# An adaLN block in fp32 split products: way of the fourth batch's h, order in the second batch, and the last output

**Profile.** One profiled execution on the slowest core, in us unless ns is written; L12 is line 12 of the kernel. 1 busy time (PEld: TensorE's weight loads), 2 busy tenths in 40 slices (PEclk: granted clock), 3 DMA queues, 4 the chain that ended last, 5 costly groups with the idle time before them and its releaser, 6 DMA issues.

```text
span 645.8 us, 14256 instructions
## 1 busy us (share of the span) xinstructions
PE 638.3 (99%) x5117; PEld 620.0 (96%) x5117; DVE 529.4 (82%) x944; ACT 297.1 (46%) x684; POOL 305.5 (47%) x263
## 2 busy tenths in 40 slices
PE   9999999999999999999999999999999999999997
PEld 6789999999999999999999999999999999999997
DVE  6798889788788888879788788888879888587465
ACT  6766644353534535354353534435354353533222
POOL 5685854444445444354454444444445444434320
PEclk9999999999999999999999999999999999999999
DMA  8454023242312424132242313324132142213100
GB/s 324 158 153 132 2 66 99 74 123 69 86 57 70 111 73 119 37 87 73 73 122 73 92 46 73 106 73 122 38 99 57 57 106 57 61 31 73 43 24 19
DMA packets 48703, 54.26 MB, mean 84 GB/s; under 512 B 5568, under 2 KB 29952, under 8 KB 48672
## 3 DMA queue, kind: packets, MB, share of 16 engines
q1 hardware_dynamic: 48672, 53.88, 29.1%
HBM read 39.34 MB, written 14.52 MB: 83 GB/s over the span
## 4 chain that ended last, share of the span: by engine, by line
PE 92%; DVE 4%; POOL 2%; issue 1%; ACT 1%; DVEq 0%; ACTq 0%; POOLq 0%
PE bank L1494 17%; PE bank L1495 17%; PE bank L1496 17%; PE bank L1519 9%; PE bank L1520 9%; PE bank L1521 9%; PE bank L1597 3%; PE bank L1599 3%; PE bank L1598 3%; POOL a_lo L551 1%; PE bank L1714 1%; PE bank L1709 1%; PE bank L1719 1%; PE bank L1628 1%; POOL w_lo L345 1%
## 5 line engine op out<-in xcount | busy, mean ns | idle before, releaser
L551 POOL TENSOR_TENSOR a_lo<-act,a_hi 128x512 fp32r<-128x512 f32 x123 | 165.0, 1342 | 230.4 <-ACT a_hi L725 226.6
L725 ACT ACTIVATE a_hi<-act 128x512 fp32r<-128x512 f32 x127 | 80.1, 631 | 214.5 <-DVE act L1055 214.5
L1494 PE MATMUL bank<-yT_hi,w_hi 128*128 128x256 f32 x512 | 143.7, 281 | 1.5 <-DVE yT_lo L1195 1.1
L1495 PE MATMUL bank<-h2T_lo,w_hi 128*128 128x256 f32 x512 | 143.4, 280 | 0.0
L1496 PE MATMUL bank<-h2T_hi,w_lo 128*128 128x256 f32 x512 | 143.1, 280 | 0.0
L1494 PE MATMUL bank<-h2T_hi,w_hi 128*128 128x256 f32 x512 | 143.0, 279 | 0.0
L1495 PE MATMUL bank<-yT_lo,w_hi 128*128 128x256 f32 x512 | 143.0, 279 | 0.0
L1496 PE MATMUL bank<-yT_hi,w_lo 128*128 128x256 f32 x512 | 142.8, 279 | 0.0
L1519 PE MATMUL bank<-w_hi,a_hi 128*128 128x256 f32 x496 | 139.4, 281 | 0.3 <-POOL a_lo L551 0.2
L1520 PE MATMUL bank<-w_lo,a_hi 128*128 128x256 f32 x496 | 139.5, 281 | 0.0
L1521 PE MATMUL bank<-w_hi,a_lo 128*128 128x256 f32 x496 | 139.4, 281 | 0.0
(11 more groups left out here) (161 smaller groups left out, 1078.7 us busy)
## 6 DMA issues: line engine op xcount, KB each, us to landing
rows<-mod_rows SPq DMA_DIRECT2D x30, 256.0 KB, 3.8
stage<-weights SPq DMA_DIRECT2D x27, 256.0 KB, 5.0
h_blocks_dram<-stage SPq DMA_DIRECT2D x104, 64.0 KB, 1.9
stage<-h_blocks_dram SPq DMA_DIRECT2D x26, 256.0 KB, 3.2
hx<-x SPq DMA_DIRECT2D x16, 256.0 KB, 4.0
x_again<-x SPq DMA_DIRECT2D x16, 256.0 KB, 3.8
out<-x SPq DMA_DIRECT2D x15, 256.0 KB, 2.1
y_blocks_dram<-stage SPq DMA_DIRECT2D x52, 64.0 KB, 1.8
```

Of the source, the lines that this page charges most:

```text
L551: pool.tensor_tensor(a_lo[:, s, :], act[:, s % NACT, :], a_hi[:, s, :].bitcast(F32), ALU.subtract).then_inc(alo_ready, 1)
L725: se.activation(a_hi[:, s, :], act[:, s % NACT, :], ACT.Copy).then_inc(ahi_ready, 1)
L1494: pe.matmul(out, w_hi[:, c:c + P], hi, start=k == 0, stop=False)
L1495: pe.matmul(out, w_hi[:, c:c + P], lo, start=False, stop=False)
```

**Old kernel.**

| what | value |
|---|---|
| time, median of 3 runs | 647.92 us (647.79 to 648.69) |
| the profiled execution, time | 647.52 us |
| its span | 645.8 us |
| PE busy (matmul) | 638.3 us, 99% |
| DVE busy | 529.4 us, 82% |
| ACT busy | 297.1 us, 46% |
| POOL busy | 305.5 us, 47% |
| idle of PE in the first 130 us that the waits view lists | 1.4 + 1.1 + 0.9 + 0.4 + 0.2 + 0.2 us |
| granted clock | 1.0 |

**Task.**

```python
mod = (_silu(L0_c) @ L0_wmod).reshape(16, 6, 1, -1)
sa, ca, ga, sb, cb, gb = (mod[:, k] for k in range(6))
ga, gb = (sign(g) * maximum(abs(g), 0.25) for g in (ga, gb))   # (2*(g>=0)-1)
h = _layernorm(x) * (1 + ca) + sa
# mixer, a residual inside it
q, k, v = split(_rms(h) @ w_qkv.T, 3); q, k = _rms(q), _rms(k)
w = exp(k)
y = sigmoid(q) * cumsum(w * v) / (cumsum(w) + 1e-06)
u, g = split(y @ w_swiglu.T, 2)
x = x + ga * (h + (u * silu(g)) @ w_out.T)
h = _layernorm(x) * (1 + cb) + sb
x = x + gb * ((silu(h @ w_gate.T) * (h @ w_up.T)) @ w_down.T)
```

**Change tried.** Three places. The fourth batch's h (index 3) is turned by a block transpose on VectorE, stored to DRAM and loaded back, as the batches after it are, in place of four transposes on TensorE; its high and low part are then made by ScalarE and GpSimd, and the counts of the later ones move by one. In the second batch ScalarE does one of the q/k squares ahead of yT_hi and the exponential ahead of the first tanh, VectorE makes the low part of y between the two halves of the third batch's layer norm (split in two functions), and the small operations on the mean square of that batch go from VectorE to ScalarE. At the end VectorE multiplies both tiles by the gate, GpSimd adds the first tile and SP stores it, VectorE adds the second and ScalarE's queue stores it.

```diff
--- before.py
+++ after.py
@@ -303,6 +303,7 @@
         d_half = sem("d_half")
         gd_half = sem("gd_half")
         out_half = sem("out_half")
+        out_last = sem("out_last")
 
         def by_feat(b):
             return b[:, :].rearrange("p (f t) -> p f t", f=KD)
@@ -410,11 +411,11 @@
 
             def put_h(b):
 
-                sp.wait_ge(h_blocks, b - 3)
+                sp.wait_ge(h_blocks, b - 2)
                 put(h_blk, h_dram, h_put)
 
             def get_h(b):
-                sp.wait_ge(h_put, 16 * QUADS * (b - 3))
+                sp.wait_ge(h_put, 16 * QUADS * (b - 2))
                 get(h_feat, h_dram, h_got)
 
             def put_h2(b):
@@ -519,6 +520,9 @@
             load_rows2(1)
             sp.wait_ge(h_done, TPB * 4)
             load_rows1(4)
+            put_h(3)
+            sp.wait_ge(wplo_ready, lo_count(NCH - 8, True))
+            get_h(3)
             sp.wait_ge(x1_ready, 2)
             mixer_rows(2)
             load_x(at(5))
@@ -532,9 +536,8 @@
             store(at(NBATCH - 2))
             load_gb(NBATCH - 1)
             B = at(NBATCH - 1)
-            for t in range(TPB):
-                sp.wait_ge(out_half, t + 1)
-                sp.dma_start(out_bat[B[0]][:, t, :], x1[:, B[2], t, :]).then_inc(out_stored[B[2]], 16)
+            sp.wait_ge(out_half, 1)
+            sp.dma_start(out_bat[B[0]][:, 0, :], x1[:, B[2], 0, :]).then_inc(out_stored[B[2]], 16)
             for k in range(2):
                 sp.wait_ge(out_stored[k], 16 * (NBATCH // 2 + k))
 
@@ -687,6 +690,7 @@
             low(g_step(0, 1), 1)
             split(24, 25)
             low(g_step(0, 2), 2)
+            hT_lo_back(3)
             split(26)
             low(g_step(0, 3), 3)
             ln2_scale(1)
@@ -704,6 +708,9 @@
                     ln2_scale(b)
                 if s < LAST:
                     low(g_step(b - 1, s), s)
+            pool.wait_ge(gd_half, 1)
+            o = x1[:, b % 2, 0, :]
+            pool.tensor_tensor(o, x_again[:, 0, :], o, ALU.add).then_inc(out_half, 1)
 
 
         @block.scalar
@@ -826,13 +833,14 @@
                     se.wait_ge(v_out, t + 1)
                     se.activation(ww_parts[t][0], tok[:, 0, t, D:3 * D], ACT.Copy).then_inc(ready, 1)
 
-            def rms_prep_second():
-
-                se.wait_ge(hsq_ready, 2 * TPB)
-                se.activation(ms[:, 1, :], hsq[:, 1, :], ACT.Copy, scale=1.0 / D, bias=EPS_RMS).then_inc(ms_ready, 1)
-                se.wait_ge(ms_ready, 2)
+            def rms_prep(B):
+
+                b, p = B[0], B[2]
+                se.wait_ge(hsq_ready, TPB * (b + 1))
+                se.activation(ms[:, p, :], hsq[:, p, :], ACT.Copy, scale=1.0 / D, bias=EPS_RMS).then_inc(ms_ready, 1)
+                se.wait_ge(ms_ready, b + 1)
                 for s, f in enumerate((4 * EPS_RMS, EPS_RMS)):
-                    se.activation(ems[:, 1, :, s], ms[:, 1, :], ACT.Copy, scale=f).then_inc(ems_ready, 1)
+                    se.activation(ems[:, p, :, s], ms[:, p, :], ACT.Copy, scale=f).then_inc(ems_ready, 1)
 
             def yT_hi_first():
 
@@ -872,7 +880,7 @@
 
             def hT_hi_back(b):
 
-                se.wait_ge(h_got, 16 * (b - 3))
+                se.wait_ge(h_got, 16 * (b - 2))
                 high_back(hT_hi, h_feat, hThi_ready)
 
             def h2T_hi_back(b):
@@ -942,17 +950,19 @@
             tanh_q_first()
             h_squares(at(1), [1])
             kv_first()
-            rms_prep_second()
+            rms_prep(at(1))
             rows_part(1)
             qk_part(at(1), 0, 0)
             split(7)
+            qk_squares(at(1), 1, 1, (0,))
             yT_hi_first()
             v_out_part(at(1), 0, 0)
-            qk_part(at(1), 1, 1)
+            qk_squares(at(1), 1, 1, (1,))
+            qk_out_part(at(1), 1, 1)
             v_out_part(at(1), 1, 1)
             split(8)
+            exp_part(at(1))
             tanh_s(0, 0)
-            exp_part(at(1))
             split(9)
             gate_out_part()
             ww_hi_part(at(1))
@@ -971,6 +981,7 @@
             split(16)
             yT_hi_part(at(1))
             h_squares(at(2))
+            rms_prep(at(2))
             b = 1
             tanh_s(b, 0)
             split(17)
@@ -995,7 +1006,6 @@
             high(s_step(b, 3), 3)
             split(21)
             tanh_g(0, 0)
-            hT_hi_part(at(3))
             split(22)
             high(g_step(0, 0), 0)
             tanh_g(0, 1)
@@ -1005,6 +1015,7 @@
             split(24)
             yT_hi_part(at(2))
             split(25)
+            hT_hi_back(3)
             high(g_step(0, 2), 2)
             tanh_g(0, 3)
             split(26)
@@ -1034,6 +1045,9 @@
             for k in range(2):
                 se.wait_ge(a_last, k + 1)
                 se.activation(a_hi[:, LAST, half(k)], act[:, LAST % NACT, half(k)], ACT.Copy).then_inc(ahi_last, 1)
+            B = at(b)
+            se.wait_ge(out_last, 1)
+            se.dma_start(out_bat[b][:, 1, :], x1[:, B[2], 1, :]).then_inc(out_stored[B[2]], 16)
 
 
         @block.vector
@@ -1089,8 +1103,7 @@
                 ln1_bn(B)
                 ln1_var(B)
 
-            def ln1_h(B, rows=None):
-
+            def ln1_scaled(B, rows=None):
                 b = B[0]
                 h = hx[:, B[4], :, :]
                 if rows is None:
@@ -1101,6 +1114,10 @@
                 for t in range(TPB):
                     ve.scalar_tensor_tensor(out=h[:, t, :], in0=h[:, t, :], scalar=mv1[:, t, 0:1],
                                             in1=rows[:, D:2 * D], op0=ALU.subtract, op1=ALU.mult).then_inc(h_part, 1)
+
+            def ln1_shifted(B, rows=rows1):
+                b = B[0]
+                h = hx[:, B[4], :, :]
                 ve.wait_ge(rstd1_ready, b + 1)
                 if isinstance(b, int) and b < 2:
                     ve.wait_ge(rep_ready, 2 * b + 2)
@@ -1108,6 +1125,11 @@
                     ve.wait_ge(h_part, TPB * b + t + 1)
                     ve.scalar_tensor_tensor(out=h[:, t, :], in0=h[:, t, :], scalar=rstd1[:, t:t + 1],
                                             in1=rows[:, 0:D], op0=ALU.mult, op1=ALU.add).then_inc(h_done, 1)
+
+            def ln1_h(B, rows=None):
+
+                ln1_scaled(B, rows)
+                ln1_shifted(B, rows1 if rows is None else rows)
 
             def blocks(blk, src, ready):
 
@@ -1401,13 +1423,13 @@
             rec_part(at(1), 1)
             gated_s(0, 3)
             y_part(at(1))
-            ln1_h(at(2))
+            ln1_scaled(at(2))
             yT_lo_part(at(1))
+            ln1_shifted(at(2))
             b = 1
             x1_part(at(0), acc_d)
             gated_s(b, 0)
             hT_lo_part(at(2))
-            rms_prep(at(2))
             ln2_stats(at(0))
             ln2_scaled(at(0))
             gated_s(b, 1)
@@ -1422,10 +1444,11 @@
             ww_lo_part(at(2))
             gated_s(b, 3)
             cum_part(at(2))
+            ve.wait_ge(wplo_ready, lo_count(NCH - 9, True))
+            h_to_blocks(at(3))
             rec_part(at(2), 0)
             gated_g(0, 0)
             rec_part(at(2), 1)
-            hT_lo_part(at(3))
             y_part(at(2))
             gated_g(0, 1)
             x1_part(at(1), acc_o)
@@ -1476,13 +1499,17 @@
                 ve.tensor_tensor(a_lo[:, LAST, half(k)], act[:, LAST % NACT, half(k)],
                                  a_hi[:, LAST, half(k)].bitcast(F32), ALU.subtract).then_inc(alo_last, 1)
             ve.wait_ge(gb_loaded, 16 * NBATCH)
-            for t, acc in enumerate((acc_d, acc_o)):
-                ve.wait_ge(d_half, t + 1)
-                o = x1[:, b % 2, t, :]
-                ve.scalar_tensor_tensor(out=acc[:, half(0)], in0=acc[:, half(0)], scalar=1.0, in1=gb_out[:, :],
-                                        op0=ALU.mult, op1=ALU.mult).then_inc(gd_half, 1)
-                ve.wait_ge(gd_half, t + 1)
-                ve.tensor_tensor(o, acc[:, half(0)], o, ALU.add).then_inc(out_half, 1)
+
+            ve.wait_ge(d_half, 1)
+            ve.wait_ge(x1_ready, NBATCH)
+            ve.scalar_tensor_tensor(out=x_again[:, 0, :], in0=acc_d[:, half(0)], scalar=1.0, in1=gb_out[:, :],
+                                    op0=ALU.mult, op1=ALU.mult).then_inc(gd_half, 1)
+            ve.wait_ge(d_half, 2)
+            ve.scalar_tensor_tensor(out=acc_o[:, half(0)], in0=acc_o[:, half(0)], scalar=1.0, in1=gb_out[:, :],
+                                    op0=ALU.mult, op1=ALU.mult).then_inc(gd_half, 1)
+            ve.wait_ge(gd_half, 2)
+            o = x1[:, b % 2, 1, :]
+            ve.tensor_tensor(o, acc_o[:, half(0)], o, ALU.add).then_inc(out_last, 1)
 
 
         @block.tensor
@@ -1765,7 +1792,6 @@
             T(at(2))
             O(b, 2)
             G(0, 0)
-            A(at(3))
             G(0, 1)
             O(b, 3)
             G(0, 2)
```

**Outcome.** New time over old: 1.0024, so close to no change.

| | time, us (median of 10) | ratio to the kernel before, 95% interval |
|---|---|---|
| before, beside it | 648.09 | |
| changed kernel | 649.74 (649.33 to 650.34) | 1.0024 (1.0016 to 1.0032) |

The account below looks back on a forecast made before the run. TensorE, busy 99% of the span, was taken to bound the kernel. Gains of 1.0 + 0.5 + 0.25 = 1.75 us from 647.92 gave 646.2 us, range 645.3 to 647.4.

Parts of the forecast that it names:

- The loop has no TensorE waits to swallow it but one of 0.3 us at its start: Loop: the 1.75 us gained ahead of it would be kept, with only one 0.3 us wait to swallow any.
- GpSimd gets one more subtraction of about 1.3 us near 85 us, where it was idle: Fourth batch's low part of h: the extra GpSimd work falls into idle time and adds nothing to the sum.
- GpSimd dragging VectorE's chain: Before the loop's first running sum: extra GpSimd work causes a new wait of some 3 us, 649.3 us; slower 0.06.
- The closed waits of the second batch: Second batch, new exponential order: waits of 0.58 and 0.20 us and a 0.37 us gap close; 1.15 together, counted 1.0.
- The four transposes: Fourth batch: its transposes leave TensorE, saving 0.44 us, with the change of operands about 0.5 us.
- The end: Last output: the add at 643.18 us starts about 0.2 us earlier, other tile's store on another queue; counted 0.25 us.

Follow-up runs that it names:

- both losses mended: Changed kernel with thirty spent instructions ahead of ScalarE's loop and the fourth batch's low part made later on GpSimd: 647.25 us beside 648.36, ratio 0.9982.

**Why the prediction was wrong.**

The prediction was 646.2 us, 1.75 us faster; the kernel took 649.74 us, 1.65 us slower than 648.09 (interval 1.0 to 2.1).

**Main cause: at the return of its loop ScalarE now waits while instructions are fetched.** The change puts four instructions more ahead of ScalarE's loop and one more into its body (152 and 250 before, 156 and 251 after, counted in the built programs). After it ScalarE stands idle 2.11 and 2.05 us at the two returns of the loop. Nine packets of instructions move between 225 and 475 us where there were none, and the passes that took 154.32 and 154.24 us take 155.10 and 154.89. The kernel before, with nothing but five instructions put ahead of that loop that wait for a semaphore long past its value, took 650.04 us for 648.12, with two such idle stretches (4.3 us in all, for 4.2 in the changed kernel) and 25 packets as well. The changed kernel with thirty such instructions took 647.80 us for 649.74, with no such idle and 16 packets; the kernel before with thirty took 648.37 for 648.36. With 152, 182 and 186 instructions ahead of the loop there is no idle at its returns, with 156 and 157 there is. By the medians it costs 1.9 us, by the traces 1.4 us in the changed kernel; with it gone no loss is left against the kernel before (ratio 0.9998, 0.9988 to 1.0007). That the idle time is the fetch itself is read from the packets, which come with it and go with it.

The Trainium skill, "Runtime: NRT & Kernel Launch", section "Instruction fetch mechanics", says that most engines hold instructions in two blocks of 256 each, and that a taken branch to a target outside them stops for a DMA fetch. The traces agree in kind: five instructions brought the idle and the packets, and thirty took them away. Which instruction stands at which edge of a block no run here shows. By that page a body of some 275 (250 as built, and the 24 reads of an accumulator that each pass of the trace shows as rows of their own) fits two blocks from most starting places and not from about the last 18 of the 256 in a block; this is an estimate, from the page's sizes.

**"The loop has no TensorE waits to swallow it but one of 0.3 us at its start": the step that failed.** It looked only for waits that could swallow a gain made earlier, and took the loop to keep its time, so that a loss in it stands in no term of the sum. The text of the loop was almost unchanged, the place of its code was not: the two returns cost 0.78 and 0.65 us in the trace, and TensorE waits 0.30 and 0.27 us at the running sums after them, where it did not wait before.

**"GpSimd gets one more subtraction of about 1.3 us near 85 us, where it was idle": failed too.** It stands in the sum at nothing. In the kernel before, GpSimd was idle from 85.7 to 88.6 us, but the subtraction was put ahead of the last weight split, which moved behind it. The two ran from 84.05 to 86.77 us, over VectorE's two operations that read two operands from SBUF, and these took 3.02 us for 1.99. (In the batch ahead, with no such subtraction beside them, two such operations take 0.88 us.) TensorE then waited 1.43 us at 92.65 us. With the subtraction put behind the weight split and those two operations they took 2.00 us, the wait 0.41 us, and the kernel 648.77 us for 649.74. The Trainium skill, "SBUF — State Buffer", section "SBUF: two separate sides", states that a VectorE operation with two SBUF inputs and a GpSimd operation that reads SBUF lock each other out, one waiting for the whole of the other. The trace agrees: the pair ends 0.28 us behind GpSimd's second operation, and is 1.03 us longer for 1.3 us more of GpSimd work. The prediction named GpSimd dragging VectorE's chain as one way to be slower, by a new wait of some 3 us, 649.3 us in all, with a chance of 0.06. The mechanism was there, at 1.43 us, half of that price. That 649.3 us lies near the measured 649.74 is luck: without the loop's idle, which no way of the prediction has, that wait left the kernel at 647.80 us.

**The closed waits of the second batch, counted 1.0 us: the size was right, in part by luck.** It is 1.06 us in the trace: 39.59 us before and 38.53 us after, from the first mixer step of the first batch to the third batch's running sum. The exponential started 0.58 us earlier, where about 0.8 us was reckoned. The wait of 0.58 us at the running sum fell to 0.28, the one of 0.20 us for a_lo stayed at 0.22, and only the gap of 0.37 us went as a whole. These three give 0.65 us of the 1.15 reckoned; the other 0.41 us came from gaps of TensorE that the list of waits does not have.

**The four transposes, counted 0.5 us: 0.41 us, but not kept.** Without them TensorE is ahead of VectorE, and it then waits for it: with the GpSimd work moved away a wait of 0.41 us stays at 91.75 us, as large as the gain. That this wait is the gain given back was not tested by itself.

**The end, counted 0.25 us: mis-sized.** The last add starts 0.16 us earlier against the last matmul, but the span ends only 0.05 us earlier against it. ScalarE's queue issues its store 0.04 us after that add has ended. With both stores on SP's queue the kernel took 649.50 us for 649.74, within the noise.

**The account, from the traces.** The second batch gave 1.06 us and the transposes 0.41. The new wait at 92.65 us took back 1.43, and the two returns of the loop 1.43: together 1.39 us slower. From the first q, k, v matmul to the last matmul, which leaves the start and the end out, the profiled executions take 630.65 us before and 632.05 us after, 1.40 us slower. With both losses mended it is 629.64 us, 1.01 us under the kernel before, and the medians say 647.25 for 648.36, 1.1 us faster.

**What stays open is the size of the fetches.** The medians give 1.94 us in the changed kernel and 1.92 us in the kernel before with five instructions, the passes of the traces 1.43 and 1.24. The count from first to last matmul sides with the passes: 632.05 less 630.67 us with thirty instructions is 1.38 in the changed kernel, and 631.95 less 630.75 is 1.20 in the kernel before. So nothing else behind the start costs time. The medians are known to about 0.6 us to each side, and the start moved by 1.4 us between executions; which of the two makes the other 0.5 us the runs do not tell.

**What to carry to other kernels.**

A change ahead of a loop moves the loop's code: compare the instruction packets and the idle "issue" of each engine at the loop's returns before and after, and if a loop grew slower that nobody touched, put some waits for a semaphore that is long past its value ahead of it, more and fewer, to see whether its place matters. An operation that fills an idle stretch of GpSimd is not free where VectorE reads two operands from SBUF at the same time; look at what it runs beside, in order, not at the idle total. Read stages against an anchor inside the trace, such as a matmul that stands once in each pass, because the start alone moved by 1.4 us from execution to execution.

**What was not expected of the hardware.**

Five instructions that only wait for a semaphore long past its value cost 1.9 us by the medians (1.2 us by the traces) when put ahead of a loop, and thirty of them nothing. An idle stretch of 2.1 us on ScalarE, which is busy for 46% of the span, cost TensorE 0.65 to 0.78 us each time, through VectorE, which waited 3.7 us for ScalarE's squares at the first return and 1.5 us in the kernel before. Two operations of VectorE on 128x256 operands from SBUF took 0.88 us with no GpSimd subtraction of 128x512 beside them, 1.99 us with one and 3.02 us with two.
